# Reordering the quantiser's masks in the front, and the per-slot low-rank B product on four row quarters of TensorE instead of two halves

**Profiler page.** How to read it: one execution, slowest core, us unless ns; L and a number is a source line. 1 busy time by engine, 2 the same in 40 slices (tenths; PEclk the granted TensorE clock), 3 DMA queues, 4 the chain that set the end, 5 groups by cost and what they waited for, 6 DMA issues and landing times.

```text
span 239.3 us, 3495 instructions
## 1 busy us (share of the span) xinstructions
PE 235.0 (98%) x1170; PEld 187.8 (78%) x1170; DVE 106.3 (44%) x211; ACT 108.9 (46%) x211; POOL 19.1 (8%) x31
## 2 busy tenths in 40 slices
PE   8999999999999999999999999999999999999994
PEld 3476788887888888888888888888888888888883
DVE  4999896259132072233333222227333322222354
ACT  3787997374042174433443334443344433444230
POOL 2425457000000000000000000000000000000000
PEclk9999999999999999999999999999999999999999
DMA  5998239990000000000000000003100000000004
GB/s 159 292 304 254 63 69 384 396 309 0 3 0 3 0 0 0 0 0 0 0 0 0 0 0 0 3 0 132 46 0 0 0 0 0 0 0 0 3 0 175
DMA packets 10336, 15.52 MB, mean 65 GB/s; under 512 B 3732, under 2 KB 5652, under 8 KB 10324
## 3 DMA queue, kind: packets, MB, share of 16 engines
q1 hardware_dynamic: 9204, 13.67, 17.8%
q0 software_dynamic: 832, 1.57, 1.9%
q10 hardware_dynamic: 288, 0.12, 0.3%
HBM read 13.27 MB, written 2.10 MB: 64 GB/s over the span
## 4 chain that ended last, share of the span: by engine, by line
PE 95%; DVE 2%; issue 1%; DVEq 0%
PE bank L1050 21%; PE bank L1051 21%; PE bank L1085 10%; PE bank L1083 10%; PE bank L963 7%; PE bank L965 7%; PE bank L964 7%; PE bank L924 2%; PE bank L1035 2%; PE bank L980 1%; PE bank L876 1%; PE bank L1014 1%; PE bank L932 1%; PE bank L1059 1%; PE bank L1058 1%
## 5 line engine op out<-in xcount | busy, mean ns | idle before, releaser
L1050 PE MATMUL bank<-c_hi,gu_w 128*128 128x512 f32 x224 | 87.3, 390 | 0.0
L1051 PE MATMUL bank<-c_lo,gu_w 128*128 128x512 f32 x224 | 87.1, 389 | 0.0
L821 DVE TENSOR_TENSOR h<-gact,bank 128x512 f32<-128x512 f32 x27 | 18.6, 689 | 84.1 <-PE bank L1051 83.1
L1050 PEld LDWEIGHTS bank<-c_hi,gu_w 128*128 128x128 f32 x224 | 42.1, 188 | 8.8
L1051 PEld LDWEIGHTS bank<-c_lo,gu_w 128*128 128x128 f32 x224 | 42.1, 188 | 8.7
L1083 PE MATMUL bank<-h_hi,d_w 128*128 128x512 f32 x104 | 40.5, 389 | 0.0
L1085 PE MATMUL bank<-h_lo,d_w 128*128 128x512 f32 x104 | 40.5, 389 | 0.0
L489 ACT ACTIVATE h_hi<-h 128x512 fp32r<-128x512 f32 x27 | 17.1, 632 | 40.8 <-DVE h L821 40.8
L483 ACT ACTIVATE gact<-bank 128x512 f32<-128x512 f32 x27 | 16.2, 599 | 42.0 <-PE bank L1051 41.9
L825 DVE TENSOR_TENSOR h_lo<-h,h_hi 128x512 fp32r<-128x512 f32 x27 | 18.7, 693 | 9.8 <-ACT h_hi L489 9.8
L1083 PEld LDWEIGHTS bank<-h_hi,d_w 128*128 128x128 f32 x104 | 19.5, 188 | 4.1
(11 more groups left out here) (137 smaller groups left out, 252.6 us busy)
## 6 DMA issues: line engine op xcount, KB each, us to landing
x<-in_x SPq DMA_DIRECT2D x4, 512.0 KB, 12.1
out_t<-x SPq DMA_DIRECT2D x8, 256.0 KB, 2.1
wg_raw<-in_wg SPq DMA_DIRECT2D x1, 1792.0 KB, 7.3
wu_raw<-in_wu SPq DMA_DIRECT2D x1, 1792.0 KB, 14.0
wd_raw<-in_wd SPq DMA_DIRECT2D x1, 1792.0 KB, 19.9
w<-in_w SPq DMA_DIRECT2D x4, 256.0 KB, 4.2
w_raw<-in_w SPq DMA_DIRECT2D x1, 1024.0 KB, 15.9
q<-in_q SPq DMA_DIRECT2D x1, 512.0 KB, 5.9
```

The costliest lines, as they stand in the source:

```text
L821: dve.tensor_tensor(h[:, parity, :], gact[:, parity, :], bank[2 * parity + 1][:, :], ALU.mult).then_inc(s["h_made"], 1)
L1050: pe.matmul(bank[2 * parity + part][:, :], w, c_hi[:, k, tok], start=(k == 0), stop=False)
L1051: mm = pe.matmul(bank[2 * parity + part][:, :], w, c_lo[:, k, tok], start=False, stop=(k == KT - 1))
```

**Old kernel.**

| quantity | value |
|---|---|
| time, median of 3 runs | 241.36 us (240.82 to 241.42) |
| profiled execution: its own time | 240.97 us |
| profiled execution: span | 239.3 us |
| PE busy | 235.0 us, 98% of the span, 1170 matmuls |
| DVE busy | 106.3 us, 44% |
| ACT busy | 108.9 us, 46% |
| POOL busy | 19.1 us, 8% |
| chain of waits | PE 95%, DVE 2%, issue 1% |
| granted TensorE clock | 9 tenths or more in all 40 slices |

**Reference program.**

```
# x: 32 sequences x 32 tokens x 512
# layer 0, cond: nearest-code quantiser with a 32-entry codebook, plus a rank-64 part
lora_delta = lora_B @ lora_A * 0.5
cb = codebook / max(abs(codebook))
normalized = (weight + lora_delta).reshape(512, 4, 128) / exp(scale_log)
idx = searchsorted((cb[:-1] + cb[1:]) / 2, normalized)
w_eff = cb[idx] * scale + lora_delta
c = x @ w_eff.T
x = x + c @ dequant4bit(q4, scale4).T + bias
# layer 1, cond: a base weight, and for each sequence a rank-16 pair picked by its slot
c = x @ W.T + b + ((x @ A[slot]) @ B[slot]) * 2
# layer 1, ffn, hidden size 1792
x = x + (silu(c @ Wg.T) * (c @ Wu.T)) @ Wd.T
```

**Patch.** In the front: the rank-64 operands are loaded twice, on partitions 0 to 63 and 64 to 127, so that the four products use 64 rows each, alternately on the two row halves of the array, with no zero rows to set; ScalarE reads the code steps before it scales tile 0; VectorE computes `jump_lo` before it scales tile 1, makes mask 3 ahead of the third weight sum and mask 4 ahead of the fourth; the five masks of the high tiles come ahead of the 4-bit levels and the dequantisation, with only the first `levels` step between; one warming matmul is taken out early and three are put in before the first mask products. Later, the rounding remainders of x and of `wc` alternate. In the second layer the masked low-rank activations take 64 columns and need no zeroed places; the B product becomes, for each token half, 32 matmuls of 32 rows by 64 columns in four rounds, each round putting the four row quarters on four different banks, and each round waits for the four banks of the round before.

```diff
-WARM_MORE = 2
+WARM_MORE = 1
+WARM_LATE = 3
...
-            sp.dma_start(lora[0:RANK0, :], a["lora"]).then_inc(lora_in, 16)
+            sp.dma_start(lora[:, :], a["lora"]).then_inc(lora_in, 16)
...
-            pool.memset(lora[RANK0:P, :], 0.0).then_inc(s["lora_padded"], 1)
-            pool.wait_ge(s["lora_padded"], 1)
-
-            pool.memset(ad_m[:, :], 0.0).then_inc(s["low_cleared"], 1)
...
             act.wait_ge(s["rscale_made"], 1)
-            act.wait_ge(s["q_sum"], 1)
-            first_scaled(0)
-            first_scaled(1)
             act.wait_ge(con_in, 16)
             act.wait_ge(s["jump_made"], 1)
...
             first_part(0, jump, CODES)
-            first_scaled(2)
-            first_scaled(3).then_inc(s["first_scaled"], 1)
+            act.wait_ge(s["q_sum"], 1)
+            for g in range(CG - 1):
+                first_scaled(g)
+            first_scaled(CG - 1).then_inc(s["first_scaled"], 1)
...
             add_lora(0)
             add_lora(1)
-            dve.wait_ge(s["rscale_made"], 1)
-            second_scaled = scaled(1)
             dve.wait_ge(s["jump_read"], 1)
             dve.wait_ge(s["jump_hi_made"], 1)
             dve.tensor_tensor(jump_lo[:, :], jump[:, CODES:2 * CODES], jump_hi[:, :].bitcast(F32), ALU.subtract
                               ).then_inc(s["jump_lo_made"], 1)
+            dve.wait_ge(s["rscale_made"], 1)
+            second_scaled = scaled(1)
+
...
             compare_low(2)
+            compare_low(3)
             add_lora(2)
-            compare_low(3)
+            compare_low(4)
             add_lora(3)
-            compare_low(4)
...
             compare_high(0)
+            compare_high(1)
             dve.wait_ge(q4_in, 16)
             levels(0)
-            compare_high(1)
             compare_high(2)
+            compare_high(3)
+            compare_high(4)
             dve.wait_ge(s2_in, 32)
             dve.wait_ge(s["levels"], 1)
             dequantised(0)
-            compare_high(3)
-            compare_high(4)
             with_lora(0)
...
-            dequantised(2)
             w2t_low(1)
             dve.wait_ge(s["high_used"], more + (2 + FIXED))
             w01_low(1)
+            dequantised(2)
...
             for k in range(KT):
                 x_low(0, k)
-
-            for k in range(KT):
                 dve.wait_ge(s["wc_hi_made"], k + 1)
...
             def lora_product(t):
-                pe.matmul(delta[t][:, :], lora[:, D + t * P:D + (t + 1) * P], lora[:, 0:D], start=True, stop=True
+                rows, at = slice(t % 2 * RANK0, (t % 2 + 1) * RANK0), D + t // 2 * P
+                pe.matmul(delta[t][:, :], lora[rows, at:at + P], lora[rows, 0:D], start=True, stop=True
                           ).then_inc(s["delta_made"], 1)
...
             lora_product(2)
             lora_product(3)
+            keep_warm(WARM_LATE)
...
-                            rows, at = slice(j * QR, (j + 1) * QR), gg * HT + j % 2 * QT
+                            rows, at = slice(j * QR, (j + 1) * QR), gg * QT
...
-                for i, places in enumerate(HALVES):
-                    if i >= 2:
-                        pe.wait_ge(s["half_added"], 4 * n + 2 * (i - 1))
+                for i in range(4):
+                    if i:
+                        pe.wait_ge(s["part_added"], 12 * n + 4 * i)
                     for gg in range(2):
                         g = 2 * n + gg
-                        for h in range(2):
-                            m, rows, tok = places[h], slice(h * HR, (h + 1) * HR), gg * TG + h * HT
-                            mm = pe.matmul(bank[KT * n + m][:, tok:tok + HT], bd[rows, g, m * P:(m + 1) * P],
-                                           ad_m[rows, gg * HT:(gg + 1) * HT], start=False, stop=(i >= 2 and gg == 1))
+                        for m in range(KT):
+                            j = (m - i) % 4
+                            rows, tok = slice(j * QR, (j + 1) * QR), gg * TG + j * QT
+                            mm = pe.matmul(bank[KT * n + m][:, tok:tok + QT], bd[rows, g, m * P:(m + 1) * P],
+                                           ad_m[rows, gg * QT:(gg + 1) * QT], start=False, stop=(i == 3 and gg == 1))
                             if gg == 1:
-                                mm.then_inc(s["c_done" if i >= 2 else "half_added"], 1)
+                                mm.then_inc(s["c_done" if i == 3 else "part_added"], 1)
```

More of the change, by code:

```diff
@@ L24 @@
 RANK0 = 64
+LORA_COLS = D + 2 * P
 LORA0 = 32.0 / 64.0
@@ L39 @@
 TG = GB * TB
-HB = GB // 2
-HR = HB * R1
-HT = HB * TB
 QB = GB // 4
@@ L49 @@
 LAST_SLOT = 2
-HALVES = ((1, 0), (3, 2), (0, 1), (2, 3))
 C_ID = 0
@@ L124, in build_program @@
         w1_lo = sb("w1_lo", [P, KT, D], F32R)
-        ad_m = sb("ad_m", [P, 2 * HT], F32)
+        ad_m = sb("ad_m", [P, 2 * QT], F32)
         def zone(name, size, *uses):
@@ L157, in build_program @@
             "zone_x", 2 * KT * T,
-            [("lora", [P, 2 * D], F32), ("idle", [P, N], BF16),
-             ("beside_x_hi", [P, KT * T - 2 * D - N // 2], F32),
+            [("lora", [P, LORA_COLS], F32), ("idle", [P, N], BF16),
+             ("beside_x_hi", [P, KT * T - LORA_COLS - N // 2], F32),
              ("q4", [P, 2, D], I32), ("s2", [P, 2, D], F32), ("lev", [P, KT, D], I32)],
@@ L187, in build_program @@
                  "rscale_made", "code0_made", "base_made", "delta_made", "dsb_made", "q_sum", "q_made", "first_scaled", "above_first", "above_low", "above_high",
-                 "diag_made", "diag_act", "diag_first", "lora_padded", "low_used", "high_used", "place_made", "jump_made",
+                 "diag_made", "diag_act", "diag_first", "low_used", "high_used", "place_made", "jump_made",
                  "levels", "w2t_made", "coded_made", "quant", "w01_hi_made", "w01_lo_made", "w2t_hi_made",
@@ L191, in build_program @@
                  "ad_made", "wc_done", "wc_hi_made", "wc_lo_made", "x1_done",
-                 "x1_made", "x1_hi_made", "x1_lo_made", "low_done", "ad_m_made", "low_cleared", "half_added",
+                 "x1_made", "x1_hi_made", "x1_lo_made", "low_done", "ad_m_made", "part_added",
                  "c_done", "c_hi_made", "c_lo_made", "gu_w_made", "d_w_made", "gate_done", "up_done",
@@ L776, in low_mask @@
                 dve.wait_ge(s["low_done"], n + 1)
[L777 to L784, removed]
+                mask = con[:, C_BM:C_BM + QT].unsqueeze(1).to_broadcast([P, 2, QT])
+                dve.tensor_tensor(ad_m[:, :].rearrange("p (g t) -> p g t", g=2),
+                                  bank[KT * n + 3][:, 0:2 * QT].rearrange("p (g t) -> p g t", g=2), mask, ALU.mult
+                                  ).then_inc(s["ad_m_made"], 1)
             def c_low(i):
@@ L891, in lora_product @@
             def lora_product(t):
-                pe.matmul(delta[t][:, :], lora[:, D + t * P:D + (t + 1) * P], lora[:, 0:D], start=True, stop=True
+                rows, at = slice(t % 2 * RANK0, (t % 2 + 1) * RANK0), D + t // 2 * P
+                pe.matmul(delta[t][:, :], lora[rows, at:at + P], lora[rows, 0:D], start=True, stop=True
                           ).then_inc(s["delta_made"], 1)
-            pe.wait_ge(s["lora_padded"], 1)
             pe.wait_ge(lora_in, 16)
@@ L1020, in _ @@
                     if m == KT - 1:
-                        pe.wait_ge(s["ad_m_made"], 4 * (n + 1))
+                        pe.wait_ge(s["ad_m_made"], n + 1)
                     for k in range(KT):
@@ L1141 @@
         "slog": v["L0_cond_scale_log"].reshape(2, P, 2, CG).transpose(1, 0, 2, 3).reshape(P, KT * CG),
-        "lora": np.concatenate([v["L0_cond_lora_A"], v["L0_cond_lora_B"].reshape(2, P, 2, RANK0).transpose(
-            3, 0, 2, 1).reshape(RANK0, D)], axis=1),
+        "lora": np.concatenate([np.concatenate([v["L0_cond_lora_A"]] * 2), v["L0_cond_lora_B"].reshape(
+            2, P, 2, RANK0).transpose(2, 3, 0, 1).reshape(P, 2 * P)], axis=1),
         "con": host_constants(np),
```

**Estimate beforehand.** TensorE was taken to set the end almost alone from about 14 us, fed before that by VectorE's weight sums and masks. 241.36 less 0.2 (front) and 0.1 (B product) gave about 241.1 us, range 239.8 to 242.6.

**After the run.** The edit cost 1.3% of the run time.

| | before | after |
|---|---|---|
| time, median of 4 runs each | 241.28 us (240.82 to 241.42) | 244.78 us (243.11 to 246.0) |
| profiled execution: its own time | 240.97 us | 246.0 us |
| profiled execution: span | 239.3 us | 244.3 us |
| PE busy | 235.0 us, 1170 matmuls | 239.2 us, 1236 matmuls |

The ratio after to before is 1.0133, 95% interval 1.0095 to 1.0171: the change made the kernel slower, by 3.2 us by the ratio. The executions after the change also lie further apart than those before, and the profiled one is the longest of the four.

What follows compares the result with a forecast made beforehand.

Steps and rivals of the forecast that it cites:

- The pace of the quarters: Second layer's B product: 64 instructions at the A product's pace take 2.1 us instead of 4.0, 1.9 us less.
- The wait: B product: each of three rounds per half waits for the round just issued, 0.3 us each, six times 1.8 us.
- the sum for B: Second layer's B product: 1.9 us saved by faster quarters less 1.8 us of waits, net 0.1 us gained.
- The other side: B product: 128 weight columns keep quarters at 62 ns per instruction, 4 to 6 us more, about 246 us; slower 0.25.
- The milder form: B product: quarters at half of the old form's pace of 62 ns, adding 2 us, 243.2 us; slower 0.25.
- The front's new order: Front, VectorE's weight sums and masks reordered: step at 15.43 us gains at most about 0.5 us; 0.2 us counted.
- the step named against it: Front: scaling all of tile 0 after the code steps are read can take back the gain of at most 0.5 us.

**Why the prediction was wrong.**

The main cause is the B product of the second layer: in four rounds of four row quarters, each of which waits until the round before has finished, it takes 3.12 us for each token half instead of 1.99, 2.26 us in all. With the old B product put back and everything else as changed, the kernel took 241.67 us, as before (ratio 1.001, interval 0.9987 to 1.0034). With the new B product alone on the old kernel it took 246.73 us against 241.84; there the clock fell behind the B products in all four executions as well, so this difference holds more than the 2.26 us.

**The pace of the quarters was the step that failed.** The sum took them at the pace of the A product, 64 instructions in 1.03 us, and counted 1.9 us saved for both halves. Without the waits they took 1.94 us for each half, 30 ns an instruction, against 1.99 us for the old 32 instructions at 62 ns: 0.1 us saved. The A product is a false model: its 64 instructions also stream 64 token columns, but it loads 128 rows and 32 weight columns where B loads 32 rows and 128 weight columns. The records of the weight loads (ns, least/median/most) go with the columns and not with the rows; L1022 is the new B product, L1000 the A product, L1035 the old B product:

```profile
L1022 PEld LDWEIGHTS bank<-ad_m,bd x128: 181/186/187, 68.5 to 86.7; 32*128 32x128 f32 x128
L1000 PEld LDWEIGHTS bank<-x,ad x128: 106/110/110, 56.4 to 72.5; 128*32 128x32 f32 x128
...
L1035 PEld LDWEIGHTS bank<-ad_m,bd x64: 182/188/188, 67.4 to 83.2; 64*128 64x128 f32 x64
```

That they set the pace of the quarters is argued, since no run changed the weight columns alone. The Trainium skill, page "TensorE: Matmul & The Clock Gate", section on LDWEIGHTS, says that a weight load takes as long as it has columns, whatever the number of rows; the three records agree with that. Its formula gives an estimate of 107 ns for 128 columns, 27 ns an instruction if four row quarters load side by side; the measured pace of 30 ns is near it, but the recorded loads, 186 ns, are longer than the formula's. The page "TensorEngine Tiling (Array Packing)" of the same skill, section on theoretical speedup, speaks of up to four times for a contraction of 32; going from two tiles to four, this case shows 1.99 against 1.94 us, so next to nothing of it.

**The wait was under-sized.** It was put at 0.3 us, from one matmul behind a change of layout (0.43 instead of 0.23 us). In a pair of kernels that differ by the waits alone (both leave out three quarters of the product and write each bank from one row quarter only), each half took 3.12 us with them and 1.95 us without: three waits cost 1.17 us, 0.39 us each, 2.3 us for the six instead of 1.8. At each wait the matmuls stand idle for 0.17 us, and the weight loads of the next round for longer, 0.30 us:

```profile
69.38 0.20 PEld L1022 LDWEIGHTS bank<-ad_m,bd 32*128 32x128 f32 x4 [0.30 <-PE bank L1022]
```

The rest is no row of its own; we read it as the last matmul's way through the array and the next round's first weight load. The old form waited for a round two places back, so that another round filled that time. With both terms right the sum for B is +2.3 - 0.1, about 2.2 us slower, where the prediction had 0.1 us faster.

**The other side was named and nearly right.** The milder form of it, the quarters at half of the old 62 ns, is what happened (30 ns), with its 243.2 us near the fastest run of the change, 243.11 us. That the two times are so close is partly luck: 243.2 starts from the median before and has the waits at 1.8 us instead of 2.3, and the median after is 1.6 us above it. That outcome lay outside the range given; the lesson is that a pace borrowed from another shape was carried into the sum, and the shape's own bound only into the rival.

**The front's new order gained a little, and the step named against it took that back.** 0.2 us gained was forecast: at most 0.5 us by the masks, less what scaling all of tile 0 on ScalarE behind the code steps costs. Two profiles have the whole changed front with TensorE at its full pace early; the timelines of the kernel before and of one of the two (idle time of TensorE ahead, and what ended it, in the bracket):

```profile
9.95 1.17 PE L911 MATMUL bank<-above,diag_fixed 128*128 128x512 f32 x4 [0.17 <-ACT diag_fixed L305]
...
10.60 1.16 PE L897 MATMUL bank<-above,diag_fixed 128*128 128x512 f32 x4 [0.86 <-ACT diag_fixed L296]
```

From these first masks' products to the high tiles' TensorE took 7.04 us in both, instead of 7.32, 0.28 us less; no run changed the order of the masks alone. But the products began at 10.34 and 10.60 us instead of 9.95, since they waited for a diagonal matrix that ScalarE makes behind all four scalings of tile 0 (1.16 us in the chain). So the high tiles' masks began at 17.38 and 17.64 us, 0.1 to 0.4 us later than before (17.27). In two more profiles, each with one front detail put back, they began at 16.95 and 17.18 us.

**The clock was not in the sum at all.** From the fastest run before, 240.82 us, to the fastest after, 243.11 us, are 2.29 us, the size of the B product's loss. The median is 3.4 to 3.5 us higher, and the profiled run 5.0. Two more losses appear in some executions.

The first is in the front. There the three 512-column warming matmuls took 1.40 us, 0.47 each, where they took 0.65 us, 0.22 each, in an execution of the kernel with the rank-64 products back on all rows: twice as long, as at the lower of TensorE's two levels, 1.2 instead of 2.4 GHz. Where that lasted until after 11 us, the front ended 1.2 to 1.5 us later. The column of the granted clock reads 1.00 there all the same; the pace of the matmuls is what shows it. The one warming matmul less is not shown to be the cause: kernels with this front came to the full pace early in two profiles and late in two. The two runs at the median, 244.78 us, have a mean granted clock of 0.998 like the fastest, so the second loss is not theirs; a late front would fit them, but no trace shows it.

The second is behind the B product with waits, where the granted clock fell to 0.50, which cost about 1.6 us in the profile after the change. It did so in the profiles of three of the five kernels that have these waits, twice in two of them; in the two of the changed kernels without such waits it stayed at 1.00. The mean granted clock of every execution says the same: it is 0.985 to 0.993 in 11 of the 22 executions with the waits, and never under 0.997 in the 20 of those two kernels and in the 26 of the kernel before. So the fall goes with the waits; what decides the execution in which it comes stays open.

**What to carry to other kernels.**

Take the pace of a packed matmul from rows with the same rows and weight columns as well as the same streamed columns. Splitting two row halves into four quarters saved 0.05 of 1.99 us here, with 64 columns streamed for 128 weight columns; that the weight load is what stops the gain is our reading. When a packed scheme needs the array to finish before the next round may write the same banks, keep another independent round in between, as the two-halves form did; each direct wait cost 0.39 us here. On a TensorE-bound kernel count such gaps twice: here the clock fell behind them in half of the executions, for about 1.6 us each time.

**What the runs showed of the hardware.**

Two rank-64 products on the two row halves ran side by side at 512 streamed columns: four instructions in 1.13 us instead of 1.98. Going from one tile of 128 rows to two of 64 paid there; going from two to four at 64 streamed columns did not (1.99 against 1.94 us).

The moment at which TensorE comes to its full pace after the start moved between executions of the same front: in one the products of 5.5 us were slow and those of 7.9 us fast, in another the matmuls at 10 us were still slow. The Trainium skill's "TensorE: Matmul & The Clock Gate", in the section on what is actually happening, says that the transition point varies, by 500 ns either way; the two profiles agree that it varies, but they differ by at least 4 us, and the measurement decides.

The granted clock fell behind gaps as short as 0.17 us each: in the four rounds TensorE was busy for 2.60 of 3.10 us, and half of the clock followed in some executions. Without the waits it was busy for all of the B product's 1.95 us, and the clock did not fall.
